# Value products of an attention kernel: two bursts per group of score tiles in place of four

## What was changed

```diff
-VAT = (7, 9, 11, 13)
+VAT = (5, 13)
```

## The program it belongs to

```python
r = jnp.arange(L)
rel = rel_emb[r[None, :] - r[:, None] + (MAX_LEN - 1)]
qk = jnp.einsum('bhld,bhrd->bhlr', q, k) / np.sqrt(HEAD_DIM)
qk = qk + jnp.einsum('bhld,lrd->bhlr', q, rel)
att = jax.nn.softmax(qk, axis=-1)
out = jnp.einsum('bhlr,bhrd->bhld', att, v)
```

## The kernel as it stood

| | before |
|---|---|
| median of 3 runs | 2729.59 us (2725.86 to 2736.61) |
| the profiled execution | 2736.08 us, span 2734.3 us |
| mean granted TensorE clock | 0.893 of full speed |
| TensorE busy (matmul) | 2164.8 us, 79% of the span |
| VectorE busy | 1927.7 us, 71% |
| ScalarE busy | 1267.5 us, 46% |
| GpSimd busy | 1636.7 us, 60% |
| key products L1056, busy, and idle before | 989.7 us, 123.6 us |
| maxima L1115, busy, and idle before | 616.9 us, 165.1 us |
| transposes L1096, busy, and idle before | 629.9 us, 5.3 us |
| value products L1038, busy, and idle before | 277.8 us, 4.3 us |

### Profiler output for the unedited kernel

The page is one execution under the profiler, slowest core; times in us unless marked ns, Lnnn a source line. Parts: engine busy times, 40 slices in busy tenths (PEclk is TensorE's granted clock), DMA queues, the critical chain, the costliest instruction groups (busy, mean ns, idle before and its releaser), DMA issues. The chain is left out here.

```text
span 2734.3 us, 65402 instructions
## 1 busy us (share of the span) xinstructions
PE 2164.8 (79%) x22352; PEld 1267.0 (46%) x22353; DVE 1927.7 (71%) x3462; ACT 1267.5 (46%) x3000; POOL 1636.7 (60%) x3032
## 2 busy tenths in 40 slices
PE   3652599957699999999999999999995777089991
PEld 2431599952233333333333333333332544089991
DVE  3442466658588888888889888898884455256666
ACT  2321355534455555555555555555552222055550
POOL 1776466632566666766667666677661476646651
PEclk8665799989899999999999999999997666589995
DMA  4111222236300000001110001100002111222226
GB/s 141 42 40 40 71 72 70 68 96 216 76 2 21 21 21 21 6 18 21 21 21 6 17 21 21 21 13 10 6 6 104 39 59 38 56 65 72 71 64 194
DMA packets 144157, 136.04 MB, mean 50 GB/s; under 512 B 35573, under 2 KB 119798, under 8 KB 143414
## 3 DMA queue, kind: packets, MB, share of 16 engines
q1 hardware_dynamic: 125062, 94.93, 13.1%
q0 software_dynamic: 18432, 37.93, 4.3%
q10 hardware_dynamic: 432, 0.07, 0.0%
HBM read 71.88 MB, written 60.98 MB: 49 GB/s over the span
## 5 line engine op out<-in xcount | busy, mean ns | idle before, releaser
L1056 PE MATMUL ps_scores<-keys,stat 64*64 64x512 f32 x4096 | 989.7, 601 | 123.6 <-ACT probs L1141 99.1
L1067 PE MATMUL ps_scores<-rel_windows,stat 64*64 64x512 f32 x4096 | 989.6, 602 | 0.0
L1141 ACT ACTIVATE probs<-ps_scores,neg_max 128x512 f32<-128x512 f32 x1024 | 695.5, 683 | 586.7 <-DVE neg_max L1115 585.5
L1115 DVE TENSOR_REDUCE neg_max<-ps_scores 128x2 f32<-128x1024 f32 x512 | 616.9, 1205 | 165.1 <-PE ps_scores L1067 164.4
L1016 POOL TENSOR_TENSOR stat<-queries,mask_block 64x128 f32<-64x128 f32 x1024 | 479.2, 468 | 353.6 <-PE ps_scores L1067 278.1
L1096 DVE STREAM_TRANSPOSE probs_T<-probs 128x1024 f32<-128x1024 f32 x512 | 629.9, 1230 | 5.3 <-ACT probs L1141 5.3
L1056 PEld LDWEIGHTS ps_scores<-keys,stat 64*64 64x64 f32 x4096 | 266.5, 132 | 661.8 <-POOL stat L1018 262.6
L1018 POOL TENSOR_TENSOR stat<-queries,mask_block 64x128 f32<-64x128 f32 x1024 | 437.6, 427 | 76.8
L1038 PEld LDWEIGHTS ps_out<-probs_T,values_diag 128*32 128x32 f32 x8192 | 209.6, 110 | 209.9 <-issue 204.5
L1038 PE MATMUL ps_out<-probs_T,values_diag 128*32 128x128 f32 x8192 | 277.8, 277 | 4.3 <-DVE probs_T L1096 4.3
L1067 PEld LDWEIGHTS ps_scores<-rel_windows,stat 64*64 64x64 f32 x4096 | 250.6, 132 | 1.4 <-issue 1.1
(11 more groups left out here) (247 smaller groups left out, 3241.3 us busy)
## 6 DMA issues: line engine op xcount, KB each, us to landing
qkv_record<-f1c_rec SPq DMA_DIRECT2D x16, 768.0 KB, 3.8
f1x_Xs<-dispatched SPq DMA_DIRECT2D x72, 129.0 KB
f2x_Xs<-dispatched SPq DMA_DIRECT2D x72, 129.0 KB
f1c_Y<-expert_out SPq DMA_DIRECT2D x32, 256.0 KB, 4.3
f2c_Y<-expert_out SPq DMA_DIRECT2D x32, 256.0 KB, 4.0
keys<-qkv_record SPq DMA_DIRECT2D x16, 256.0 KB
queries<-qkv_record SPq DMA_DIRECT2D x16, 256.0 KB
queries<-qkv_record SPq DMA_DIRECT2D x128, 32.0 KB
```

The costliest lines, as they stand in the source:

```text
L1056: m = nc.tensor.matmul(out, SQ[n % NS][0:64, h, :, :].rearrange("p h a -> p (h a)"), KT[q][0:64, h, :], start=True, stop=False)
L1067: m = nc.tensor.matmul(out, SQ[n % NS][64:128, h, :, :].rearrange("p h a -> p (h a)"), R[64:128, w0:w0 + L], start=False, stop=True)
L1115: nc.vector.reduce_max(nmx[U % NPAIR][:], psS[U % NPAIR][:], AX, negate=True).then_inc(s_mx, 1)
L1141: nc.scalar.activation(Pr[s][:, n % 2, :], psS[s][:, n % 2, :], ACT.Exp, bias=nmx[s][:, n % 2:n % 2 + 1], accum_out=rs[:, G % 2, tt:tt + 1 ...
```

## Forecast, written ahead of the run

In attention, VectorE was taken to set the pace when its next score pair is ready, otherwise TensorE. 2729.6 + 12 (ordinary groups) + 32 (waits for the copies) = 2774 us, range 2750 to 2794.

## On the chip

Run time went up by 2.2%.

The changed kernel takes 2790.36 us (median of 8, 2784.15 to 2793.58) against 2729.56 us for the kernel before on the same chip (median of 8, 2725.04 to 2736.61): 60.8 us more, ratio 1.0218 (95% interval 1.0203 to 1.0233), so it is slower. The profiled execution took 2791.96 us, its span is 2790.1 us, the mean granted TensorE clock 0.885.

The account below looks back on a forecast made before the run.

Parts of the forecast that it names:

- The cause and the direction: In attention, two long bursts and a first burst too early for ScalarE's copies make the kernel slower, to 2774 us; chance 0.85.
- The cost of a group with that wait, a copy group: First group of values per batch: the maximum starts 3.4 us later, 1.4 given back, so 2.0 us each, 32 us.
- fewer interruptions later in the group: In the group that waits for the copies, they give back some 1.4 of the 3.4 us.
- The ordinary groups: Attention groups without the copy wait: waits of 2.8 against 2.2 us, less restarts; 0.25 us more each, 12 us over 48.
- the two waits of VectorE: In an ordinary group, VectorE waits 1.2 us after the first long burst, about 1.6 us after the one behind tile 13.
- the restarts saved: In an ordinary group, two interruptions of TensorE fewer save about 0.35 us.
- The way to the other side: Double bursts pack tighter with larger lead; ordinary groups gain 1 us each and outweigh the copies: about 2715 us; faster 0.05.

## Review

### Why the prediction was right, and which term was too small

**The cause and the direction: right.** The kernel became slower by 60.8 us (2729.56 to 2790.36), where 44 us were forecast: 32 for 16 groups that would have to wait for ScalarE, 12 for the other groups. The main cause is a collision once in each of the 16 batches. The first burst of value products, moved from behind tile 7 to behind tile 5, comes 2.5 us before ScalarE has finished the four copies of the batch's values that the products read. TensorE waits 2.47 us there, 16 times, 39.6 us in all; the kernel before had no such wait. With the bursts left where the change put them, and only the copies made two tiles earlier, the kernel lost 6.9 us (on another chip, against the kernel before on that chip) instead of 60.8. So 54 us hang on the copies.

**The cost of a group with that wait, a copy group: forecast 2.0 us, measured 3.5 to 3.7.** This is the term that was too small. The forecast had VectorE's maximum behind the burst start 3.4 us later, and 1.4 us of that given back by fewer interruptions later in the group; the maximum started 4.8 us later, and 1.3 us were given back. So nearly the whole miss lies in the burst. The forecast let it run behind the wait at its usual pace, some 2.0 us. It took 3.3 us. Late in the 2.47 us for which TensorE stood idle, or in the burst behind them, the granted clock fell from 2.4 to 1.2 GHz in each of the 16, and the window of one such burst shows a mean of 0.55. When TensorE was kept busy with eight products of no use during the wait, the burst began right behind the copies as before, the clock stayed at 1.00, the burst took 1.9 us, and the group cost 2.0 us more than before, the figure of the forecast. That kernel lost 34.5 us, so the clock was worth about 26 of the 60.8; the copy groups of the two traces, 25.4 to 25.6 and 23.9 us, say the same, 25 us over 16 batches. The Trainium skill, in "TensorE: Matmul & The Clock Gate", section "Part 1: The HAM clock gate", says that a monitor sets the array's clock by how busy it has recently been, at 1.2 or 2.4 GHz; the trace agrees, with 0.55 in the burst behind the idle stretch and 1.00 where that stretch was filled.

**The ordinary groups: forecast 0.25 us each, measured 0.10.** The forecast put the two waits of VectorE at 1.2 and 1.6 us; they are 1.00 and 1.51, against four of 0.23, 0.51, 0.51 and 0.93 before. So the waits grew by 0.33 us and not by 0.6, and 0.23 us of that came back, where the forecast had 0.35 for the restarts saved. Over 47 groups that is 5 us and not 12. That the length of the bursts matters little is also shown by the kernel with the same two bursts after tiles 7 and 13, clear of the copies: 13.5 us over the kernel before, 0.2 us in each of 63 groups.

**The range: held with some luck.** The two terms missed in opposite directions, 32 us forecast against 57 in the 16 groups and 12 against 5 in the others, so a good quarter of the first miss was covered by the second. The measured time lies 4 us below the upper end of the range, 2794 us, which was not added up from any term; a fall of the clock stood in none of them.

**The way to the other side: wrong by its size.** The forecast's opposite case was an ordinary group that gains 1 us and outweighs the copies. With two bursts it gained nothing. With four short bursts after tiles 5, 9, 11 and 13 it did gain 0.63 us, 30 us over 47 groups, but the 16 copy groups, with the same wait and a fall of the clock in 13 of them, took back some 44 us, and that kernel lost 17.0 us. So the first burst's early place is good for 47 groups and bad for 16, and the sum of a change in a list of places is not the sum of its most frequent group.

Early copies together with four bursts from tile 5 on were not tried. If the ordinary groups kept their 0.63 us and the copy groups lost nothing, that kernel would be some 30 us faster than the kernel before, an estimate from the traces above.

### What to carry to other kernels

When work is moved earlier, look at every wait at its head and ask in which rounds it is not yet met: here a condition that 47 groups never noticed cost 3.6 us in each of the other 16, and these 16 decided the time. Price such a wait not by its length alone, but also by the pace of TensorE behind it: an idle stretch of 2.47 us was followed by 3.3 us for a burst of 1.9. The remedy tried here was to move the producer, not the consumer: the copies two tiles earlier took away 54 of 60.8 us.

### What was unexpected of the hardware

One idle stretch of 2.47 us in an else busy TensorE could make the granted clock fall to 1.2 GHz: in the changed kernel it did in 16 of 16 batches. With four short bursts and the same wait it fell in 13 batches and not in the other three, and a copy group took 23.24 us where it stayed and 26.20 us in one where it fell; why some batches escaped stays open. An idle stretch of 0.40 us behind the products of no use left it at 1.00, in all 16 copy groups.
